# A transformer tower on eight cores: fp32 products laid apart in the order of work, and four more idle products

**Profiler page.** How to read it: one execution, slowest core, us unless ns; L and a number is a source line. 1 busy time by engine, 2 the same in 40 slices (tenths; PEclk the granted TensorE clock), 3 DMA queues, 4 the chain that set the end, 5 groups by cost and what they waited for, 6 DMA issues and landing times.

```text
span 303.8 us, 9823 instructions; the slowest of 8 cores (291.8 to 303.8 us)
## 1 busy us (share of the span) xinstructions
PE 271.1 (89%) x3810; PEld 227.5 (75%) x3810; DVE 223.7 (74%) x880; ACT 192.8 (63%) x337; POOL 127.1 (42%) x132
## 2 busy tenths in 40 slices
PE   0279497999999999999999999999999999898794
PEld 0256182799898866998888875998889999777683
DVE  5999962888876458889846889797117599849863
ACT  1024564978777578556976763796769975583561
POOL 5361044059554244887252124694000399600200
PEclk9999758888888888888888888999999999999999
DMA  5522874865571552795005300649736000043012
GB/s 142 125 73 68 176 179 82 218 226 115 108 183 31 88 132 94 208 169 146 3 5 72 71 2 0 169 136 208 185 44 134 5 0 3 18 92 73 0 51 87
DMA packets 25627, 29.81 MB, mean 98 GB/s; under 512 B 11019, under 2 KB 22411, under 8 KB 24302
## 3 DMA queue, kind: packets, MB, share of 16 engines
q1 hardware_dynamic: 24814, 27.10, 37.7%
q0 software_dynamic: 768, 2.10, 3.1%
HBM read 17.13 MB, written 8.91 MB: 86 GB/s over the span
## 4 chain that ended last, share of the span: by engine, by line
PE 72%; DVE 9%; ACT 6%; issue 4%; DMA 3%; SPq 2%; POOL 1%; another core or an unknown queue 1%; ACTq 0%; DVEq 0%; POOLq 0%
PE ps L1121 23%; PE ps L1142 12%; PE ps L1135 12%; PE ps L1296 6%; PE ps L1212 5%; PE ps L1270 5%; PE ps L1242 4%; PE ps L1226 4%; ACT rk L698 2%; SPq L530 2%; ACT rq L698 1%; DVE rq L1004 1%; ACT kc L698 1%; DMA ks<-split 1%
## 5 line engine op out<-in xcount | busy, mean ns | idle before, releaser
L681 POOL TENSOR_TENSOR rq<-rq,mx 128x512 f32<-128x512 f32 x64 | 68.0, 1091 | 60.2 <-DVE mx L1004 60.1
L1004 DVE CUSTOM_DVE_ANT_0 rq<-ps,rq 128x128 f32<-128x128 f32 x256 | 55.8, 285 | 11.4 <-PE ps L1121 9.6
L779 ACT ACTIVATE rk<-ps 128x512 f32<-128x512 f32 x64 | 37.2, 649 | 16.5 <-PE ps L1121 16.4
L698 ACT ACTIVATE split<-ps 128x512 bf16<-128x512 f32 (+1 forms) x48 | 28.0, 596 | 26.4 <-PE ps L1135 11.3
L653 POOL TENSOR_TENSOR rstd<-veps,neghalf 128x2 f32<-128x2 f32 x24 | 18.2, 757 | 61.3 <-DVE veps L928 61.0
L1121 PE MATMUL ps<-ident,rk 128*128 128x128 f32 x256 | 42.1, 291 | 0.0
L698 ACT ACTIVATE kc<-ks 96x1024 bf16<-96x1024 bf16 x32 | 35.7, 1160 | 0.0
L1121 PE MATMUL ps<-ident,rq 128*128 128x128 f32 x256 | 35.6, 290 | 0.0
L698 ACT ACTIVATE rq<-ps 128x512 f32<-128x512 f32 x47 | 26.6, 603 | 10.6 <-PE ps L1212 7.3
L1121 PEld LDWEIGHTS ps<-ident,rq 128*128 128x128 f32 x256 | 31.2, 149 | 1.2 <-issue 0.9
L1121 PEld LDWEIGHTS ps<-ident,rk 128*128 128x128 f32 x256 | 29.3, 149 | 0.0
(11 more groups left out here) (102 smaller groups left out, 505.1 us busy)
## 6 DMA issues: line engine op xcount, KB each, us to landing
q_dram<-split SPq DMA_DIRECT2D x6, 384.0 KB, 4.5
k_dram<-split SPq DMA_DIRECT2D x6, 384.0 KB, 3.0
ks<-k_dram SPq DMA_DIRECT2D x6, 384.0 KB, 4.4
qs<-q_dram SPq DMA_DIRECT2D x6, 384.0 KB
out<-h SPq DMA_DIRECT2D x8, 256.0 KB, 3.1
ks<-split SPq DMA_DIRECT2D x12, 128.0 KB, 3.1
qs<-split SPq DMA_DIRECT2D x12, 128.0 KB
ks<-k_dram SPq DMA_DIRECT2D x6, 256.0 KB, 5.5
```

Source lines behind the costliest of these rows:

```text
L681: gps.tensor_tensor(part_, part_, mx[:, GB * u:GB * (u + 1)].unsqueeze(2).broadcast_to([P, GB, S]), ALU.subtract).then_inc(centred, 1)
L698: return nc.scalar.activation(dst, src, ACT.Copy)
L779: nc.scalar.activation(pt5[:, u].rearrange("p x b y -> p b x y"), ps[bank][:, :].rearrange("p (b x y) -> p b x y", b=GB, y=2), ACT.Exp, sc ...
L1004: ins = vec.tensor_tensor_reduce(out=rq3[:, n, :], in0=ps[bank][:, b * S:(b + 1) * S], in1=rq3[:, n, :], scale=1.0, scalar=LOWEST, op0=ALU ...
```

**Starting point.**

| | us |
|---|---|
| median of 3 runs | 304.5 (304.04 to 305.21) |
| the profiled execution, its own time | 305.59 |
| span of its slowest core, core 2 | 303.8 |
| TensorE (PE) busy | 271.1 (89%) |
| VectorE (DVE) busy | 223.7 (74%) |
| ScalarE (ACT) busy | 192.8 (63%) |
| GpSimd (POOL) busy | 127.1 (42%) |

**Computes.**

```python
h = layernorm(word_emb[ids] + pos_emb + type_emb[types]) * gamma + beta      # (128, 128, 256), fp32
x = layernorm(h)
q, k, v = x @ Wq, x @ Wk, x @ Wv                                             # 16 heads of 16
rel = clip(l - m, -64, 64) + 64
logits = (q k^T + q . Ek[rel] + k . Eq[rel] + Eq[rel] . Ek[rel]) / 4
attn = softmax(logits)
h = h + attn @ v + sum_m attn[l, m] Ev[rel]
x = layernorm(h)
xr, xk = mu_r * x + (1 - mu_r) * x_prev, mu_k * x + (1 - mu_k) * x_prev      # x_prev: the token before
h = h + sigmoid(xr @ W_r) * (square(relu(xk @ W_k)) @ W_v)
```

**Patch.** Every step of `PLACES` gets a new number and every product of `BANKS` a new bank. In the new order the query products of group 0 come straight behind the key products, and its two value products follow later, one ahead of the first relative product and one among them. In the later groups the two products of a projection, and those of the feed-forward part, stand between relative products and other steps. `warm` gets a second place, number 69, with four products more; they wait until the second key product of group 0 has been emptied from its bank and write to that bank. The work itself is the same. The diff, cut to the fp32 products, the steps around them and the idle products:

```diff
--- before.py
+++ after.py
-WARM = 16
+WARM = (16, 4)
 WARM_BANK = 0
 
 PLACES = dict(
-    turn1=((28, 32), (102, 110), (374, 378), (684, 686)),
-    warm=((26,),),
-    k=((40, 44), (133, 142), (412, 429), (704, 709)),
-    k_first=((41, 50), (134, 143), (418, 448), (713, 735)),
-    k_third=((48, 62), (141, 163), (440, 471), (717, 782)),
-    q=((63, 78), (125, 182), (403, 436), (703, 723)),
-    v=((59, 60), (337, 361), (617, 682), (935, 1002)),
-    relq=((83, 86, 89, 98, 99, 107, 108, 113, 118, 119, 120, 137, 179, 180, 186, 187),
-        (306, 307, 311, 320, 328, 333, 336, 352, 395, 397, 406, 407, 408, 419, 420, 425),
-        (561, 564, 565, 566, 568, 578, 586, 626, 627, 648, 661, 662, 664, 675, 676, 698),
-        (841, 855, 857, 858, 864, 865, 866, 874, 875, 890, 911, 912, 916, 926, 930, 931)),
-    relk=((145, 146, 147, 150, 151, 156, 157, 158, 159, 160, 164, 165, 166, 173, 175, 178),
-        (358, 359, 365, 366, 367, 368, 382, 383, 387, 388, 393, 394, 400, 411, 421, 426),
-        (611, 612, 615, 616, 618, 637, 638, 640, 642, 646, 647, 657, 658, 666, 667, 680),
-        (886, 887, 888, 893, 894, 899, 900, 904, 905, 906, 908, 910, 918, 919, 923, 924)),
-    gate=((576, 656), (834, 872), (1087, 1097), (1115, 1122)),
-    key=((591, 674), (844, 938), (1095, 1098), (1118, 1123)),
-    value=((631, 705), (862, 1042), (1109, 1110), (1130, 1136)),
...
+    turn1=((30, 33), (116, 118), (362, 366), (678, 695)),
+    warm=((29, 69),),
+    k=((40, 41), (129, 152), (384, 393), (707, 716)),
+    k_first=((45, 53), (130, 181), (400, 401), (715, 734)),
+    k_third=((49, 58), (153, 207), (419, 433), (725, 744)),
+    q=((51, 52), (176, 209), (417, 431), (737, 767)),
+    v=((83, 100), (314, 331), (646, 673), (863, 920)),
+    relq=((89, 91, 92, 95, 96, 102, 106, 107, 108, 120, 122, 123, 124, 165, 179, 180),
+        (323, 341, 347, 348, 351, 353, 354, 357, 379, 380, 381, 386, 395, 397, 402, 425),
+        (549, 556, 568, 597, 601, 623, 625, 626, 633, 637, 648, 667, 674, 679, 680, 681),
+        (831, 832, 840, 847, 853, 854, 866, 867, 901, 902, 905, 912, 913, 917, 924, 930)),
+    relk=((136, 137, 138, 143, 145, 146, 147, 148, 158, 159, 163, 166, 167, 169, 172, 173),
+        (364, 370, 372, 374, 377, 378, 388, 389, 390, 396, 403, 409, 410, 412, 413, 414),
+        (612, 613, 614, 617, 627, 628, 629, 631, 632, 642, 656, 658, 660, 662, 663, 676),
+        (877, 878, 883, 884, 887, 891, 892, 897, 898, 906, 907, 916, 922, 925, 926, 927)),
+    gate=((562, 652), (888, 962), (1060, 1097), (1113, 1123)),
+    key=((589, 729), (933, 985), (1072, 1099), (1120, 1127)),
+    value=((599, 753), (998, 1028), (1088, 1102), (1133, 1134)),
...
 BANKS = dict(
-    k=((4, 1), (3, 2), (3, 0), (1, 0)),
-    q=((5, 3), (0, 7), (6, 1), (7, 3)),
-    v=((6, 7), (0, 0), (0, 7), (6, 6)),
-    gate=((1, 3), (4, 1), (6, 5), (4, 6)),
-    key=((2, 3), (1, 0), (4, 2), (7, 2)),
-    value=((7, 4), (5, 6), (0, 3), (0, 7)))
...
+    k=((1, 0), (3, 5), (1, 5), (6, 5)),
+    q=((3, 6), (3, 7), (0, 3), (2, 4)),
+    v=((3, 6), (6, 4), (1, 7), (4, 6)),
+    gate=((6, 7), (7, 2), (7, 3), (4, 3)),
+    key=((1, 2), (0, 5), (6, 3), (6, 0)),
+    value=((6, 6), (4, 2), (2, 1), (7, 5)))
...
             def warm(g, i):
 
-                pe.wait_ge(meanvar[0], GB)
-                for _ in range(WARM):
-                    mm(ps[WARM_BANK][:, 0:P], ident[:, :], ident[:, :], start=True, stop=True)
+                bank = WARM_BANK
+                if i == 0:
+                    pe.wait_ge(meanvar[0], GB)
+                else:
+                    bank, n = place("k", g, 1)
+                    pe.wait_ge(empty[bank], n + 1)
+                for _ in range(WARM[i]):
+                    mm(ps[bank][:, 0:P], ident[:, :], ident[:, :], start=True, stop=True)
```

More of the change, by code:

```diff
@@ L40 @@
 PIECES = 8
-WARM = 16
+WARM = (16, 4)
 WARM_BANK = 0
 PLACES = dict(
-    ids_load=((0,), (16,), (87,), (204,)),
+    ids_load=((0,), (17,), (38,), (288,)),
     types_load=((1,),),
     pos_load=((2,),),
[L48 to L58, removed]
-    warm=((26,),),
-    wk_load=((27,),),
-    turn1=((28, 32), (102, 110), (374, 378), (684, 686)),
[L62 to L66, removed]
-    k=((40, 44), (133, 142), (412, 429), (704, 709)),
-    k_first=((41, 50), (134, 143), (418, 448), (713, 735)),
-    k_left=((42, 54), (135, 144), (424, 449), (714, 736)),
-    k_second=((43, 61), (139, 154), (428, 453), (715, 762)),
-    cut_rest=((45, 74),),
-    k_third=((48, 62), (141, 163), (440, 471), (717, 782)),
-    mu_load=((49,),),
-    wq_load=((51,),),
-    wv_load=((58,),),
-    v=((59, 60), (337, 361), (617, 682), (935, 1002)),
-    q=((63, 78), (125, 182), (403, 436), (703, 723)),
[L78 to L84, removed]
-    relq=((83, 86, 89, 98, 99, 107, 108, 113, 118, 119, 120, 137, 179, 180, 186, 187),
[3 rows of a table removed]
-    q_load=((88, 90, 92, 94, 116, 117), (280, 305, 309, 348, 350, 356), (481, 531, 532, 579, 582, 584),
-        (802, 881, 882, 883, 884, 885)),
-    relq_out=((95, 96, 97, 103, 104, 114, 115, 127, 128, 129, 132, 138, 181, 188, 195, 196),
[3 rows of a table removed]
-    relk=((145, 146, 147, 150, 151, 156, 157, 158, 159, 160, 164, 165, 166, 173, 175, 178),
[3 rows of a table removed]
-    q_save=((), (148, 300), (415, 573), (780, 845)),
-    late_load=((149,),),
-    relk_out=((152, 153, 155, 161, 162, 168, 169, 170, 171, 172, 174, 176, 177, 184, 185, 191),
[3 rows of a table removed]
[L105 to L108, removed]
[3 rows of a table removed]
-    row_max=((199, 200, 205, 210, 211, 213, 215, 230, 231, 243, 244, 246, 267, 268, 281, 282),
[3 rows of a table removed]
-    centre=((201, 206, 207, 220, 221, 222, 232, 233, 242, 252, 253, 258, 278, 285, 288, 289),
[3 rows of a table removed]
-    probT=((223, 226, 228, 229, 247, 248, 249, 256, 269, 270, 271, 277, 279, 286, 292, 293),
[3 rows of a table removed]
-    exp_out=((225, 227, 235, 236, 250, 251, 254, 257, 273, 283, 290, 291, 296, 297, 301, 302),
[3 rows of a table removed]
[L128 to L146, removed]
-    mix_r=((552, 621), (795, 848), (1068, 1070), (1111, 1120)),
-    mix_k=((567, 655), (796, 937), (1075, 1078), (1117, 1121)),
-    gate=((576, 656), (834, 872), (1087, 1097), (1115, 1122)),
-    gate_out=((577, 660), (836, 873), (1088, 1106), (1127, 1128)),
-    key=((591, 674), (844, 938), (1095, 1098), (1118, 1123)),
-    key_out=((629, 678), (852, 960), (1096, 1101), (1119, 1134)),
-    square=((630, 696), (853, 983), (1100, 1102), (1129, 1135)),
-    value=((631, 705), (862, 1042), (1109, 1110), (1130, 1136)),
-    value_out=((651, 716), (863, 1048), (1124, 1125), (1132, 1137)),
-    store=((895, 896), (1008, 1059), (1126, 1131), (1133, 1138)),
-    values=((), (), (), (1085, 1086)),
-    positions=((), (), (), (1089, 1093)))
@@ L160 @@
-BANKS = dict(
-    turn1=((5, 4), (4, 5), (7, 4), (5, 1)),
-    pair=((1,),),
-    k=((4, 1), (3, 2), (3, 0), (1, 0)),
-    v=((6, 7), (0, 0), (0, 7), (6, 6)),
-    q=((5, 3), (0, 7), (6, 1), (7, 3)),
-    relq=((2, 1, 6, 3, 0, 7, 2, 6, 1, 3, 4, 4, 4, 5, 4, 0), (4, 0, 3, 7, 0, 5, 6, 4, 2, 3, 4, 5, 0, 4, 5, 2),
-        (6, 7, 5, 2, 0, 6, 3, 1, 6, 6, 6, 7, 4, 5, 6, 3), (6, 2, 4, 6, 7, 0, 3, 5, 2, 7, 2, 1, 6, 3, 2, 5)),
-    relk=((5, 6, 0, 3, 7, 6, 1, 5, 0, 4, 3, 7, 2, 6, 0, 1), (2, 1, 2, 4, 1, 3, 2, 3, 0, 1, 4, 7, 5, 7, 6, 1),
-        (6, 7, 4, 3, 5, 3, 6, 2, 0, 1, 5, 2, 0, 2, 1, 4), (6, 4, 5, 0, 1, 4, 2, 5, 6, 3, 7, 4, 5, 0, 7, 4)),
-    logits=((2, 1, 3, 6, 0, 5, 3, 4, 1, 5, 2, 6, 2, 6, 5, 3), (6, 2, 5, 3, 6, 7, 3, 5, 7, 6, 0, 3, 4, 2, 5, 3),
-        (6, 2, 0, 4, 1, 7, 4, 5, 4, 2, 7, 4, 5, 0, 3, 2), (1, 3, 2, 7, 5, 4, 6, 0, 7, 5, 0, 1, 7, 5, 4, 2)),
-    probT=((6, 2, 6, 0, 1, 0, 5, 4, 0, 1, 2, 4, 0, 3, 6, 2), (4, 2, 0, 6, 4, 7, 4, 6, 2, 1, 0, 1, 6, 5, 2, 4),
-        (5, 2, 1, 5, 6, 4, 7, 6, 5, 1, 6, 1, 5, 3, 2, 6), (3, 1, 4, 5, 2, 0, 1, 7, 6, 5, 4, 1, 0, 5, 4, 7)),
-    weigh=((4, 1, 1, 3), (2, 2, 3, 5), (2, 3, 7, 0), (3, 5, 3, 4)),
-    turn=((5, 5, 7, 6), (7, 1, 3, 5), (2, 6, 2, 3), (2, 6, 1, 6)),
-    weigh_rel=((2, 1, 5, 7), (7, 1, 7, 1), (3, 6, 5, 0), (7, 1, 7, 0)),
-    turn2=((4, 4), (6, 0), (5, 6), (6, 1)),
-    gate=((1, 3), (4, 1), (6, 5), (4, 6)),
-    key=((2, 3), (1, 0), (4, 2), (7, 2)),
-    value=((7, 4), (5, 6), (0, 3), (0, 7)))
@@ new lines @@
+    type=((3,), (37,), (126,), (318,)),
+    gather=((4, 5, 6, 7), (22, 23, 24, 35), (151, 154, 155, 178), (420, 421, 429, 430)),
+    add=((8, 9), (44, 48), (186, 187), (564, 566)),
+    tabs_load=((10,),),
+    scales_load=((11,),),
+    mu_load=((12,),),
+    stats0=((13, 16), (56, 76), (309, 311), (565, 604)),
+    wk_load=((14,),),
+    root0=((15, 19), (57, 77), (310, 325), (595, 605)),
+    apply0=((18, 20), (65, 87), (313, 326), (606, 608)),
+    stats1=((21, 26), (82, 93), (339, 358), (651, 666)),
@@ new lines @@
+    root1=((25, 28), (109, 111), (340, 359), (668, 669)),
+    apply1=((27, 32), (110, 112), (360, 361), (670, 683)),
+    warm=((29, 69),),
```

(91 more changed lines are left out.)

**Forecast.** TensorE, busy 89% of the span, was taken to bound the slowest core, at a cost set by the granted clock. Some 2.4 and 1 us won against 2 us lost were summed to -2 to -3 us: 301.5 us, range 292 to 306.

**After the run.** Slower: a run takes 3.7% more time than it did.

The changed kernel takes 317.3 us (median of 4 executions, 316.1 to 330.7) against 304.9 us (304.0 to 307.3) for the kernel before beside it: 1.037 times the time, 95% interval 1.026 to 1.048. It is slower by 12.5 us, where 2 to 3 us less was forecast. The profiled execution took 316.13 us. In some executions the cores of one die show a lower granted clock than the others and take longer, so the ratio leaves out the one of 330.7 us (four cores at 0.81 to 0.83), while the times of the experiments are medians of all executions of a run.

A forecast was written before the change was run, and what follows sets the result against it.

The forecast's parts named there:

- TensorE bounds the slowest core, and the granted clock sets what it costs: Whole span of core 2: TensorE busy 89%, chain of waits on it for 72%; mean clock 0.89, 303.8 us.
- The clock will fall again at about 28 us, as key and query products make the same fp32 run: Head, up to 28 us: nearly the same fp32 work as before, so the granted clock was expected to fall again.
- The head gains 2 to 3 us: Head: value products fill the 3.80 us gap, first relative products run faster, query parts come earlier; sum -2 to -3 us.
- 2.4 and 1 us won against 2 us lost: Head: low clock costs some 2.4 us, 1 us or so off the 2.03 us wait at 48.41 us; one value product 2 us.
- The value product pushed behind the gap costs 2 us, the idle products nothing: Head: one value product (2 us) moves among the relative products; the four idle products are small and lie inside the wait.
- Later the order only permutes the work of a busy TensorE: After the head: the new order only permutes work of a busy TensorE; no gain or loss was priced.
- The strongest way to the other side: 307 us, by bank waits and a 0.81 clock on all cores: Whole kernel: 0.81 clock stays, reaches all eight cores or lasts longer, and bank waits come up: 307 us; slower 0.19.
- standing apart of the fp32 products: Whole kernel: standing apart keeps the clock from falling on every core, about 293 us; one chance in four.

**Why the prediction missed.**

**Main cause.** The kernel got slower by 12.5 us, and mainly because in the new order TensorE stands still on every core at two places for its own next packet of instructions, 4.55 us near 147 us and 2.60 us near 214 us on core 4 (3.38 to 5.94 and 1.49 to 4.22 over the cores), and runs at a granted clock of 0.5 for 3.4 to 6.8 us behind nearly every stop. On core 4 the two stages that hold them have 9.9 us more excess over their work than before. With one sixteenth of the bytes in the later query and key loads the same order, idle products left in, took 303.9 us, and without the idle products but with all bytes 316.7 on the same chip; the same cut in the old order brought 2.2 us. With all bytes kept, and three loads only held back past the place, the first stop fell from 4.55 to 1.06 us on core 4 and below 0.5 us on six other cores. Without the four idle products, which are 8 products in the trace, the stop fell 8 products later on all eight cores: its place goes by the count of instructions. The second cause is the end: three feed-forward steps of group 2 no longer fill the waits of the last chain, which costs 7.8 us of excess on core 4. Moving them back, and holding the three loads back, brought 9.4 us of a loss of 16.4 on another chip.

**How a new order does that.** The stopped products were not moved into a place where data is late. They come back to back: two steps of 64 products and one of 32, whose durations add up to about 4 us (2.22, 0.36 and 1.58) without the stop. The old order laid relative products, the step of 32, a key product of 2.39 us and transposes between the two steps of 64. The stream of instructions is used up faster there: from product 1587 to product 1705 of the program TensorE needs 1.98 us where the old order needs 4.70 (core 4). At the same time the loads of the next group keep the DMA engines 98% busy (97.6% from 144 to 148 us) with packets of 8 KB that took 0.60 to 1.06 us each. The instruction packet, 16,384 bytes, came at 148.7 us when TensorE had nothing left; the old order got its packet at 142.8 us into a queue share of 0.2%. The Trainium skill, page "Runtime: NRT & Kernel Launch", section "Instruction fetch mechanics", says that each engine's sequencer drives its own DMA queue, which brings instructions in blocks of 16 KiB (256 instructions), and that the cost is mostly hidden. The trace agrees on the size: packets of 16,384 bytes, 30 or 31 on a core. (An estimate by that page's 256: 30 packets are 7,680 instructions, and TensorE's products and weight loads are 7,636 together.) On the hiding it differs: here one block was waited for 4.55 us, and the measurement decides. What the runs do not show is why the packet was asked for, or served, so late; whether it stood in a queue behind the loads or was requested late was not separated. That the loads make it late is shown. With three loads of the old order held back so that they ran beside these products, a packet started on core 4 at product 1737 instead of some 1710, and the kernel took 304.4 us against 303.7, as TensorE was not yet out of instructions.

Point by point:

- *TensorE bounds the slowest core, and the granted clock sets what it costs.* Right for the kernel before; after, busy time hardly changed (271.1 and 274.1 us), and most of the loss is idle time. A busy share of 88% hid it: it was 89% before.
- *The clock will fall again at about 28 us, as key and query products make the same fp32 run.* Half right. It fell at 26.5 to 26.9 us on cores 4 to 7, and not to 0.81 at all on cores 0 to 3. As the slowest core sets the time, the better half brought nothing.
- *The head gains 2 to 3 us.* The mechanism held: on core 2 0.72 us idle instead of 3.80 ahead of the first relative product, and 40 of these in 1.34 us instead of 2.29 (1.34 to 1.98 over the cores). The size was a little high: 1.7 us on core 4 and 1.9 on core 0 at the first logits, and from 0.7 us lost to 4.4 won over the cores. On core 0 a stretch at half clock was only moved: 6.8 us at 35.2 and 3.4 at 48.9 before, 3.4 us at 34.3 and 6.8 at 47.9 after. The terms that the prediction named, 2.4 and 1 us won against 2 us lost, also add up to 1.4 us and not to the 2 to 3 of its sum.
- *The value product pushed behind the gap costs 2 us, the idle products nothing.* The gain above is net of the first. The second is shown: without the four idle products the kernel took 316.7 us, with them 317.3 (on another chip).
- *Later the order only permutes the work of a busy TensorE.* **This step failed.** It took the order of all steps behind 60 us as neutral because TensorE was busy there. On core 4 all of the loss lies behind 145 us; core 1, the slowest of the profiled execution, comes to the same step 8.4 us later than before (149.9 us instead of 141.5), and it has more stops without a releaser on the way, 1.04 us at 85.6 us and 2.12 at 93.1. The loss is of two kinds, both of which depend on order alone: what TensorE's steps do to the supply of its own instructions while loads run, and what work is left to fill the last chain. No row had been read of either stretch.
- *The strongest way to the other side: 307 us, by bank waits and a 0.81 clock on all cores.* Right in direction, wrong in mechanism and too small. No bank wait shows at the stops, and four cores never had the 0.81 clock. With the price of the failed step left out, the range ended at 306 us, 11 us short.

What stays open: 7.0 us of the loss in the run with both parts mended (in its trace the second stop is still there on five cores, and one near 90 us on six), the reason for the late packet as said, and why fewer cores fall to the 0.81 clock in the new order. That standing apart of the fp32 products does it was only argued.

**What to carry to other kernels.**

A new order of a full engine is not neutral because the engine is busy: look for the places where it puts many short instructions back to back beside bulk loads, since the instruction packets share the DMA engines with them, and read the instruction queue's row next to any wait that only "issue" ends. Issue the load behind the dense run, or keep long products between runs of short ones while loads are in flight; only the first of the two was tried by itself here. Keep back independent work for the last dependent chain, and count that work in microseconds before and after a reordering.

**What the runs showed of the hardware.**

- The stop on core 4 falls behind the same product, the 119th of the 128, in three kernels with different loads: 4.55 us as changed, 1.16 with one sixteenth of the bytes, 1.06 with three loads held back. With 16 instructions fewer ahead of it (the four idle products) it falls behind the 127th. The place is set by the program, the length by the DMA traffic.
- After the stops the granted clock was 0.5 for 3.4 or 6.8 us, so a short stop was paid a second time in slow products: eight that take 1.89 us at the end took 3.78.
- The 0.81 clock began at 27.6 to 28.3 us on cores 2 to 5 of the kernel before, and at 47.2 to 47.4 on cores 6 and 7, and ended 162 to 163 us later each time (159 on cores 4 to 7 of the changed kernel), though TensorE went on as dense. Cores 0 and 1, on the die of 2 and 3, never had it and were at 1.00 but for short stretches at 0.5. The Trainium skill, page "TensorE: Matmul & The Clock Gate", section "Seeing it yourself", has a limiter of 13/16 for the whole die once three of its cores run dense matmuls, held while the load lasts. The level agrees (0.8125); in these traces single cores of a die were spared and it ended under load, and the measurement decides.
- On the third chip the changed kernel had 34 of 64 core executions at a mean clock of 0.95 or more, the kernel before 8 of 88. At that clock the kernel before takes 287 us on a core and the changed one 301 (medians), so the loss is no matter of the clock level.
